# Experts of a routed block: all eight on every row, or rows sorted by expert into eleven slot tiles

**Profile.** How to read it: one execution, slowest core, us unless ns; L and a number is a source line. 1 busy time by engine, 2 the same in 40 slices (tenths; PEclk the granted TensorE clock), 3 DMA queues, 4 the chain that set the end, 5 groups by cost and what they waited for, 6 DMA issues and landing times.

```text
span 235.1 us, 4708 instructions
## 1 busy us (share of the span) xinstructions
PE 182.1 (77%) x1732; PEld 139.2 (59%) x1732; DVE 187.0 (80%) x419; ACT 110.9 (47%) x215; POOL 114.2 (49%) x124
## 2 busy tenths in 40 slices
PE   0696999869996899975999159956579999985900
PEld 0584765658565786655875049945477577763700
DVE  2677699987899977999479997796966467997991
ACT  3338955475543765437365350452353654544210
POOL 1067599004960049800920463465312367877871
PEclk9999999999999799999799758999976999999785
DMA  5998202600056000420020002034341611000001
GB/s 161 310 356 305 101 3 54 262 0 3 3 177 225 0 0 0 129 96 0 17 73 0 0 0 70 22 107 162 121 149 39 214 59 43 8 0 22 0 22 45
DMA packets 14224, 19.74 MB, mean 84 GB/s; under 512 B 1257, under 2 KB 11625, under 8 KB 14209
## 3 DMA queue, kind: packets, MB, share of 16 engines
q1 hardware_dynamic: 13312, 17.86, 22.7%
q0 software_dynamic: 608, 1.58, 2.0%
q10 hardware_dynamic: 288, 0.11, 0.2%
HBM read 11.16 MB, written 6.82 MB: 76 GB/s over the span
## 4 chain that ended last, share of the span: by engine, by line
DVE 48%; PE 28%; issue 8%; ACT 5%; DMA 5%; POOL 3%; SPq 0%; DVEq 0%; ACTq 0%; POOLq 0%
DVE at L1027 11%; PE bank L355 6%; DVE ews_lo L892 5%; PE bank L356 5%; PE bank L357 5%; PE bank L410 3%; DVE qf L1042 3%; PE bank L418 2%; PE bank L422 2%; DMA ctx_sb<-in_ctx_t 2%; DVE st L898 2%; DVE vv L1051 2%; DMA scratch_sh<-kf 2%; DVE at L1030 2%; DVE ctx_lo L892 1%
## 5 line engine op out<-in xcount | busy, mean ns | idle before, releaser
L1027 DVE RECIPROCAL at<-at 128x512 f32<-128x512 f32 x8 | 26.7, 3343 | 0.0
L1310 POOL TENSOR_TENSOR xnT_lo<-full,xnT_hi 128x512 fp32r<-128x512 f32 x10 | 12.7, 1287 | 14.6 <-ACT full L676 14.6
L703 ACT ACTIVATE ctx_hi<-at 128x512 fp32r<-128x512 f32 x8 | 5.0, 631 | 28.5 <-DVE at L1030 28.5
L1323 POOL TENSOR_SCALAR ctx_hi<-ctx_sb 128x1024 fp32r<-128x1024 f32 x3 | 3.2, 1055 | 31.5 <-PE bank L410 31.5
L1291 POOL TENSOR_TENSOR rs_cur<-ve,neg_half 128x4 f32<-128x4 f32 x8 | 9.7, 1212 | 14.9 <-issue 9.4
L355 PE MATMUL bank<-wo_hi,ctx_hi 128*128 128x256 f32 x32 | 10.7, 335 | 6.6 <-DVE ctx_lo L892 6.6
L1042 DVE TENSOR_SCALAR qf<-bank,cols_sb 128x512 f32<-128x512 f32 x16 | 11.3, 746 | 5.2 <-PE bank L410 5.2
L369 PE MATMUL bank<-ident_sb,xn 128*128 128x128 f32 x64 | 10.5, 316 | 6.1 <-ACT full L676 5.1
L725 ACT ACTIVATE qf<-bank,cols_sb 128x512 f32<-128x512 f32 x16 | 10.2, 692 | 9.6 <-PE bank L410 9.6
L434 PE MATMUL bank<-qf,kvd 128*32 128x512 f32 x128 | 14.6, 595 | 0.2 <-DVE kvd L1082 0.2
L355 PE MATMUL bank<-ews_hi,kT_hi 128*128 128x512 f32 x32 | 14.0, 438 | 0.6 <-DVE kf L1144 0.6
(11 more groups left out here) (237 smaller groups left out, 650.6 us busy)
## 6 DMA issues: line engine op xcount, KB each, us to landing
ew_st<-in_ew SPq DMA_DIRECT2D x4, 768.0 KB, 4.6
scratch_x<-xs SPq DMA_DIRECT2D x4, 512.0 KB, 4.3
scratch_sh<-kf SPq DMA_DIRECT2D x4, 512.0 KB, 3.0
out<-kf SPq DMA_DIRECT2D x4, 512.0 KB, 3.0
xs<-in_x SPq DMA_DIRECT2D x1, 1536.0 KB, 11.3
ctx_sb<-in_ctx_t SPq DMA_DIRECT2D x3, 512.0 KB, 4.8
x_cur<-xs SPq DMA_DIRECT2D x3, 512.0 KB, 4.0
ctx_sb<-in_ctx_t SPq DMA_DIRECT2D x2, 256.0 KB, 5.3
```

What stands on the lines that cost most here:

```text
L1027: dve.reciprocal(at[:, c, :], at[:, c, :]).then_inc(rden_ready, 1)
L1310: pool.tensor_tensor(pair[1][:, m, :], full[:, m, :], pair[0][:, m, :].bitcast(F32), ALU.subtract)\
```

**Timings so far.**

- time, median of 3 runs: 237.69 us (236.37 to 241.25)
- time of the profiled execution: 236.91 us
- its span: 235.1 us
- PE (TensorE) busy: 182.1 us, 77%
- DVE (VectorE) busy: 187.0 us, 80%
- ACT (ScalarE) busy: 110.9 us, 47%
- POOL (GpSimd) busy: 114.2 us, 49%

**Task.**

```
x_moe = x[index_b, index_t]                                # 512 rows of 256
expert_scores = sigmoid(x_moe @ eg_w.T + eg_b)             # 8 experts
top1_idx = argmax(expert_scores + exp_bias, axis=-1)
h1 = einsum('md,ehd->meh', x_moe, ew1) + eb1               # hidden size 128
h2 = einsum('md,ehd->meh', x_moe, ew2) + eb2
z = ln(silu(h1) * h2, sel_ln_g, sel_ln_b)
out_all = einsum('meh,edh->med', z, ew3) + eb3
expert_out = take_along_axis(out_all, top1_idx)            # one expert of eight
final_out = shared_out.at[index_b, index_t].set(
    shared_moe_out + expert_out * expert_w)
```

**Change tried.** The choice is turned into a place for each row. Matmuls against a triangular matrix and a matrix of ones count, for each row, how many rows before it chose the same expert, and how many chose each expert in all. VectorE makes a slot number of it: every expert has its own whole tiles of 128 slots, at most 4 + 8 - 1 = 11 tiles in all. GpSimd scatters the normed rows to these slots in a DRAM buffer that was filled with zeros, SyncE loads the slot tiles, and each tile is transposed, split and put through the one expert that owns it; its weights' column is read from a register on TensorE. The results are stored to a second DRAM buffer, GpSimd gathers them in the order of the rows, VectorE weighs and adds, and GpSimd scatters the rows to the output. The order of the shared FFN's pieces around it changes too, and the routing step moves ahead of some of them.

```diff
     M = MT * P
     EC = ew.shape[1]
     ECB = EC // NB
+    NS = MT + E - 1
...
     scratch_x1 = nc.dram_tensor("scratch_x1", (N, D), F32).ap()
     scratch_sh = nc.dram_tensor("scratch_sh", (N, D), F32).ap()
+    scratch_in = nc.dram_tensor("scratch_in", (NS * P, D), F32).ap()
+    scratch_out = nc.dram_tensor("scratch_out", (NS * P, D), F32).ap()
...
+            si, so = by_tile(scratch_in), by_tile(scratch_out)
+            sp.wait_ge(moe_consts, 2)
+            sp.dma_start(si, zero_sb[:].unsqueeze(1).to_broadcast([P, NS, D])).then_inc(zeroed, 16)
             with sp.Fori(1, NB) as b:
                 store_x1(b)
-            with sp.Fori(0, NB) as b:
+            def store_ffn(b):
                 sp.wait_ge(sh_ready, 2 * b + 4)
                 sp.dma_start(s2[:, bass.ds(b * T, T), :], sh).then_inc(sh_stored, 16)
                 sp.wait_ge(yo_ready, 2 * b + 4)
                 sp.dma_start(o[:, bass.ds(b * T, T), :], yo).then_inc(out_stored, 16)
+            with sp.Fori(0, NB - 1) as b:
+                store_ffn(b)
+            sp.wait_ge(slotted, 16 * MT)
+            sp.dma_start(slot_in[0][:, 0:2, :], si[:, 0:2, :]).then_inc(in_slots_0, 16)
+            sp.dma_start(slot_in[0][:, 2:8, :], si[:, 2:8, :]).then_inc(in_slots_2, 16)
+            sp.dma_start(slot_in[1][:, 0:NS - 8, :], si[:, 8:NS, :]).then_inc(in_slots_8, 16)
+            store_ffn(NB - 1)
+            for n in range(3):
+                last = min(4 * n + 4, NS)
+                sp.wait_ge(rows_out, last)
+                sp.dma_start(so[:, 4 * n:last, :], slot_out[n][:, 0:last - 4 * n, :]).then_inc(y_stored, 16)
             sp.wait_ge(scattered, 16 * MT)
...
+            z_t(2)
+            ffn_down(2)
+            rank, total = bank[5][:, 64:64 + MT * E].rearrange("p (t e) -> p t e", t=MT), bank[5][:, 128:128 + E]
...
+            pe.wait_ge(oh_ready, 1)
+            pe.matmul(rank, tri_sb[:], oh[:], start=True, stop=False)
+            for t in range(MT - 1):
+                pe.matmul(rank[:, t + 1:MT, :], ones_f[:], oh[:, t, :].unsqueeze(1).to_broadcast([P, MT - 1 - t, E]),
+                          start=False, stop=(t == MT - 2))
+            for t in range(MT):
+                last = pe.matmul(total, ones_f[:], oh[:, t, :], start=(t == 0), stop=(t == MT - 1))
+            last.then_inc(pe_rank, 1)
+            z_t(3)
+            ffn_down(3)
+            def slot_t(j):
+                if j in (0, 2, 8):
+                    pe.wait_ge({0: in_slots_0, 2: in_slots_2, 8: in_slots_8}[j], 16)
+                if j >= 2:
+                    pe.wait_ge(xs_hi, j - 1)
                 for k in range(KD):
-                    last = mm3(bank[j][:], cut(xgT2, ALL, k, tok(t)), cut(ew2, ALL, k * EP + j), k == 0, k == KD - 1)
+                    last = pe.transpose(bank[j % 2][:, k * P:(k + 1) * P], in_rows_of(j)[:, k * P:(k + 1) * P], ident_sb[:])
+                last.then_inc(pe_xs, 1)
+            def expert_up(j, at_):
+                if j >= 3:
+                    pe.wait_ge(hzm_ready, j - 2)
+                dst, i = bank[5 + j % 3][:, 0:2 * H], j % 4
+                pe.matmul(dst, owner24[:, j, :], eb3p[:, 0:2 * H], start=True, stop=False)
+                pe.wait_ge(xs_ready, j + 1)
+                for k in range(KD):
+                    w = tuple(a[:, bass.ds(at_ + k * E * 2 * H, 2 * H)] for a in ew_flat)
+                    last = mm3(dst, cut(xsT2, ALL, k, slice(i * P, i * P + P)), w, False, k == KD - 1)
                 last.then_inc(pe_hm, 1)
...
-            def expert_down(t):
-                pe.wait_ge(zTm_ready, t + 1)
-                for j in range(EP):
...
-                    mm3(down_bank[u][:], cut(zTm2, ALL, t % 2), cut(ew2, ALL, KD * EP + j), True, True)\
-                        .then_inc(pe_ym, 1)
...
+            def z_expert_t(j):
+                pe.wait_ge(znm_ready, j + 1)
+                if j:
+                    pe.wait_ge(zm_hi, j)
+                pe.transpose(bank[4][:, 0:P], znm[:, j % 2, :], ident_sb[:]).then_inc(pe_zm, 1)
+            def expert_down(j, at_):
+                if j >= 2:
+                    pe.wait_ge(rows_out, j - 1)
+                dst = bank[2 + j % 2][:, 0:D]
+                pe.matmul(dst, owner24[:, j, :], eb3p[:, 2 * H:2 * H + D], start=True, stop=False)
+                pe.wait_ge(zm_ready, j + 1)
+                mm3(dst, cut(zTm2, ALL, j % 2), tuple(a[:, bass.ds(at_ + KD * E * 2 * H, D)] for a in ew_flat), False, True)\
+                    .then_inc(pe_ym, 1)
...
-            z_expert_t(0)
-            for t in range(MT):
-                if t + 2 < MT:
-                    for j in range(EP):
-                        expert_up(t + 2, j)
-                expert_down(t)
+            pe.wait_ge(owner_ready, 2)
+            pe.wait_ge(hz_ready, 2 * NB)
+            pe.wait_ge(yo_ready, 2 * NB + 2)
+            pe.wait_ge(sh_ready, 2 * NB + 2)
+            pe.wait_ge(z_hi, NB)
+            weights_at = [pe.value_load(ew_at[0:1, j:j + 1], min_val=0, max_val=(E - 1) * 2 * H) for j in range(NS)]
+            slot_t(0)
+            slot_t(1)
+            for j in range(NS + 3):
+                if j < NS:
+                    expert_up(j, weights_at[j])
+                if j + 2 < NS:
+                    slot_t(j + 2)
+                if 2 <= j < NS + 2:
+                    z_expert_t(j - 2)
+                if j >= 3:
+                    expert_down(j - 3, weights_at[j - 3])
...
-            def pick_hidden(t):
-                pick(t, lambda j: bank[j], pe_hm, part_h, hs_ready, h_pick)
-            def pick_down(t):
-                pick(t, lambda j: down_bank[EP * t + j], pe_ym, part_y, fin_ready, y_pick)
...
+            def slot_evac(j):
+                i = slice((j % 4) * P, (j % 4) * P + P)
+                src = bank[j % 2][:, 0:D].rearrange("p (k q) -> p k q", k=KD)
+                act.wait_ge(pe_xs, j + 1)
+                if j >= 4:
+                    act.wait_ge(pe_hm, j - 3)
+                    act.wait_ge(xs_ready, j - 3)
+                act.activation(xsT2[0][:, :, i], src, ACT.Copy)
+                act.activation(xs_full[:, :, i], src, ACT.Copy).then_inc(xs_hi, 1)
+            def expert_gate(j):
+                act.wait_ge(pe_hm, j + 1)
+                if j >= 2:
+                    act.wait_ge(hum_ready, j - 1)
+                act.activation(sgm[:, j % 2, :], bank[5 + j % 3][:, 0:H], ACT.Sigmoid).then_inc(sgm_ready, 1)
+            def expert_z(j):
...
+                act.activation(zfm[:, j % 2, :], bank[4][:, 0:P], ACT.Identity, bias=col(C_EB), scale=col(C_EG))
+                act.activation(zTm2[0][:, j % 2, :], bank[4][:, 0:P], ACT.Identity, bias=col(C_EB), scale=col(C_EG))\
                    .then_inc(zm_hi, 1)
...
+            slot_evac(0)
+            slot_evac(1)
+            for j in range(NS + 2):
+                if j < NS:
+                    expert_gate(j)
+                if j + 2 < NS:
+                    slot_evac(j + 2)
+                if j >= 2:
+                    expert_z(j - 2)
...
             step[0] = 0
             dve.wait_ge(xg_in, 16 * MT)
             for t in range(MT):
...
-            shared_out(1, (1,))
+            swiglu_norm(1, False)
+            rows_lo(NB + 3)
             dve.wait_ge(rsg_ready, 1)
...
-            shared_out(NB - 1)
+            rank, total = bank[5][:, 64:64 + MT * E].rearrange("p (t e) -> p t e", t=MT), bank[5][:, 128:128 + E]
+            step[0] = 0
+            dve.wait_ge(pe_rank, 1)
+            link(slot_step, dve.tensor_tensor(gt[:], bcl(total, MT), bc(cols_sb[:, C_THR:C_THR + MT], E), ALU.is_gt))
+            link(slot_step, dve.reduce_sum(tiles[:], gt[:], AX_X))
+            link(slot_step, dve.tensor_tensor(below[:], bc(tiles[:], E),
+                                              cols_sb[:, C_LESS:C_LESS + E * E].rearrange("p (a b) -> p a b", a=E), ALU.mult))
+            link(slot_step, dve.reduce_sum(first[:], below[:], AX_X))
+            link(slot_step, dve.scalar_tensor_tensor(slot_e[:], bc(first[:], MT), float(P), rank, ALU.mult, ALU.add))
+            link(slot_step, dve.tensor_tensor(slot_e[:], slot_e[:], oh[:], ALU.mult))
+            link(slot_step, dve.reduce_sum(slot_f[:], slot_e[:], AX_X))
+            dve.tensor_copy(slot[:], slot_f[:]).then_inc(slot_ready, 1)
+            link(slot_step, dve.tensor_tensor(past[:], bcl(cols_sb[:, C_J:C_J + NS], E), bc(first[:], NS), ALU.is_ge))
+            link(slot_step, dve.reduce_sum(owner[:], past[:], AX_X))
+            dve.tensor_scalar(ew_at[:], owner[:], 1.0, float(2 * H), ALU.subtract, ALU.mult).then_inc(owner_ready, 1)
+            dve.tensor_scalar(owner24[:], owner[0:3 * E, :].unsqueeze(2).to_broadcast([3 * E, NS, P]),
+                              cols_sb[0:3 * E, C_EXP:C_EXP + 1], None, ALU.is_equal).then_inc(owner_ready, 1)
+            shared_out(2)
+            expert_biases()
+            shared_out(3)
             dve.wait_ge(swt_ready, 2)
...
```

(178 more changed lines are left out.)

253 lines of the change are left out of this document (36 added, 217 removed).

**After the run.** Run time went up by 12.1%.

| | before | after |
|---|---|---|
| time, median of 4 runs | 239.47 us | 265.87 us |
| ratio | | 1.1207, 95% interval 1.1121 to 1.1292 |
| profiled execution, its span | 236.91 us, 235.1 us | 265.17 us, 263.3 us |

The change makes the kernel 28.6 us slower. The first part of the page of the kernel after: busy time, share of the span, instructions.

What follows compares the result with a forecast made beforehand. The prediction took the kernel, once the choice is known, to be bound by the experts' stage, a dense TensorE stream. Choice at 178, first tile 194, tiles to 236, end near 257 us: forecast 257 us, 80% range 246 to 269.

Steps and rivals of the forecast that it cites:

- steps in series: Before the first tile and after the last up product: added work on the path, about 15 us and over 20 us.
- about 15 us: Before the first tile: ranks, four scatters and landing, load, transpose and split, partly behind the last shared FFN.
- The tiles: Expert loop: eleven slot tiles at 3.5 to 4 us each, about 42 us, from 194 to 236 us.
- 3.5 to 4 us a tile: Each slot tile on TensorE: nine weight matmuls of 256 columns at 0.28 us, two bias matmuls, three transposes.
- TensorE's saving: Expert products: eleven tiles at about 42 us replace 61 us of matmuls, saving TensorE roughly 20 us.
- 61 us for 144 matmuls: Experts' stage of the kernel before: TensorE busy time, 512 columns at some 0.42 us each.
- Behind the last up product: Kernel's end: norm to copy about 7 us, store 3, four gathers 6 to 7, last sum and scatter about 5.
- The sum: Whole kernel: choice at 178, first tile 194, tiles to 236, span end near 257; about 258 with 2 us outside.
- no slower: Whole kernel: 3 us a tile, routing 6 us earlier, shared work hiding most; end near 235 us; within 2% 7%, faster 5%.

**Why the forecast held in its direction and missed in two of its sizes.**

**The main cause.** The change was forecast to be slower because it puts steps in series in front of the first expert product and behind the last one, and it is slower for that reason: the change costs 28.6 us (ratio 1.1207), and with those steps taken away (constants instead of register loads, slot tiles loaded without waiting for the scatters, the last shared batch's low part made before the scatters, no way back through DRAM) the kernel took 245.35 us. That is 20.6 of the 28.6 us; three tiles fewer took off another 6.3 us. All products of the kernel before can be formed without knowing the choice, and TensorE was busy for 40.6 of the 45.3 us between the choice and its last product; after the change it is busy for 9.0 of the 28.2 us between the choice and the first tile.

**The step that failed: "about 15 us" before the first tile.** The forecast put the first tile at 194 us, 16 us behind the choice; it came at 206.9 us, 28.2 us behind it. The list of ranks, scatters, load and transpose was right piece by piece (a scatter 1.05 us, landing 2.5 us, a load 2.7 us), and the first slot rows were there at 195.9 us, 17 us behind the choice; but they were not what held the first tile. Two things were left out. The eleven loads of weight addresses into TensorE's registers were not in the sum at all: they run in TensorE's own queue behind the last wait and take 9.06 us. With constants in their place the kernel took 257.83 us, 8.2 us less, and the front shrank from 28.2 to 19.5 us. And the shared FFN did not hide the way to the slots: its last down product waited 8.7 us for a GpSimd step that stands behind the four scatters, so that the two ran one after the other. Moving both (the low part ahead of the scatters, the loads ahead of the waits) brought 5.2 us, 261.07 us; there the product waited 5.3 us for VectorE instead. The new order of the shared FFN also left two of its down products until the choice was made or later, where the kernel before had one: its last rows were ready at 184.4 us before, at 197.85 us after, and still only at 195.4 us with the steps in series taken away.

**The tiles: forecast 42 us to the last up product, measured 33 us (206.9 to 239.7).** The price of 3.5 to 4 us a tile was made from the mean recorded duration of a 256-column matmul, 0.28 us. Pipelined matmuls overlap in the records, and their distance is what counts. TensorE's timeline of the kernel after (start, duration), inside one tile at the full clock (2.4 GHz) and one at the lower (1.2 GHz):

```profile
214.28 0.28 PE L398 MATMUL bank<-ews_hi,xnT_lo 128*128 x1
214.40 0.28 PE L399 MATMUL bank<-ews_lo,xnT_hi 128*128 x1
...
216.96 0.42 PE L399 MATMUL bank<-ews_lo,xnT_hi 128*128 x1
217.17 0.41 PE L397 MATMUL bank<-ews_hi,xnT_hi 128*128 x1
```

They follow each other every 0.12 us or every 0.21 us, less than half and half of what the records give one. The Trainium skill, "TensorE: Matmul & The Clock Gate", section "Back-to-back issue gap", gives as the isolated gap of a single matmul columns over 2.4 GHz plus 2.5 ns, or columns over 1.2 GHz: by it 0.109 and 0.213 us for 256 columns, and in this trace, a stream in which each matmul loads its own weights, the lower clock agrees and the full one is near. From 221 to 228 us, mostly at the lower clock, TensorE was itself the limit (busy for 7.00 of 7 us); where it ran at the full clock, GpSimd set the pace of the tiles. Its timeline of one tile (start, duration):

```profile
230.37 0.60 POOL L1419 TENSOR_TENSOR rsm<-vem,neg_half 128x1 f32<-128x1 f32 x1 [0.81 <-DVE vem L1256]
230.95 0.72 POOL L1414 TENSOR_TENSOR xnT_lo<-full,xnT_hi 128x256 fp32r<-128x256 f32 x1
231.63 0.45 POOL L1423 TENSOR_TENSOR ctx_lo<-kf_sum,ctx_hi 128x128 fp32r<-128x128 f32 x1
232.07 0.47 POOL L1401 TENSOR_SCALAR xs<-qf,cw 128x256 f32<-128x256 f32 x1
232.63 0.73 POOL L1404 TENSOR_TENSOR xs<-xs,qf 128x256 f32<-128x256 f32 x1
233.31 0.55 POOL L1419 TENSOR_TENSOR rsm<-vem,neg_half 128x1 f32<-128x1 f32 x1
```

Three steps for the tile and two of the rows' base sum, 2.9 us from one inverse root (rsm) to the next without a gap. With three of the eleven tiles left out the tiles' stretch was 7.2 us shorter, 2.4 us a tile.

**TensorE's saving.** Forecast were some 20 us less work; its busy time went from 182.1 to 183.5 us. The same overlap was in the forecast's figure for the kernel before, 61 us for 144 matmuls of 512 columns at some 0.42 us each, more than the 47 us from the first of them to the end of the last. TensorE's timeline of the kernel before (start, duration):

```profile
193.10 0.40 PE L355 MATMUL bank<-ews_hi,kT_hi 128*128 128x512 f32 x1
193.33 0.40 PE L356 MATMUL bank<-ews_hi,kT_lo 128*128 128x512 f32 x1
```

At 0.23 us apart, 144 of them are some 34 us, an estimate from these starts. After the change there are 99 of half the width, whose recorded durations add up to 37 us instead of 61, but biases and transposes per tile came in, and a good part of them ran at the lower clock (0.72 granted in the tiles' part, 0.95 over the expert products before), where starts lie further apart.

**Behind the last up product: forecast "over 20 us" (236 to 257), measured 23.6 (239.7 to 263.3).** The way back, that is, the store and the four gathers, is in series with the end: without it the kernel took 259.43 us, 6.3 us less. The terms of the sum were right here: 7.2 us to the last copy of a tile's result (about 7 forecast), 2.5 for the store (3), 5.4 from there to the first scatter of the output (6 to 7 for the gathers).

**The sum.** The front was 12 us short and the tiles 9 us too long; the second error hid most of the first, so that the time came as near as it did is luck in its two largest terms. The span of the profiled execution ended 6 us later than the sum had it, and the time of 265.87 us lies 9 us over the forecast of 257 (the sum had named 2 us outside the span, the forecast left them out), within its range of 246 to 269. The way to "no slower" that the forecast named (first tile at 186 us, 3 us a tile, nothing lost at the ends) was not near: even with the steps in series taken away the first tile came at 196.2 us, behind the shared FFN's last rows (195.4 us) and a load of slot tiles (196.1 us), and the eleven tiles kept the time at 245.35 us. With three tiles fewer as well it was 238.47 us, a ratio of 1.0099 (1.0048 to 1.0150) to the kernel before.

**What stays open.** Whether the loads can be hidden altogether (ahead of the last shared down product, in its wait) was not tried, nor the base sums on another engine than GpSimd, nor the old order of the shared FFN with sorted rows. What the trip to the slots costs by itself no run shows: loaded from other rows, without a wait for the scatters, the first slot tiles landed no sooner (196.1 against 195.9 us). Where the remaining 1% lies no run shows.

**What to carry to other kernels.**

Sorting work by a choice made on the chip makes every product wait for the choice; the products that it saves have to be worth more than the whole way from the choice to the first sorted tile plus the way back, here 28 and 17 us. Before pricing such a way by its DMAs, list what stands in each engine's own queue ahead of the first product: address loads and a step of the other branch held the first product here, while the first slot rows lay ready 11 us before it (195.9 against 206.9 us). Count the tiles that hold no rows as well: eleven cover any choice, and by the reference the default input fills six. Price a pipelined matmul by the distance of starts in the timeline, not by the mean duration of its group.

**What the runs showed of the hardware.**

- Eleven loads of a register from on-chip memory took 9.06 us in TensorE's queue, and 0.45 us remained with constants: (9.06 - 0.45) / 11 = 0.78 us each. The profile shows no instruction for them, only "issue" time. The addressing by a register itself showed no cost: at the full clock matmuls of 256 columns start 0.12 us apart with register addresses (214.28 and 214.40 us in the kernel after) and with constants (217.22 and 217.34 us in that run).
- TensorE's granted clock was low at the start of the tiles' part, then full, then low again (stretches of the kernel after):

```profile
206.90:214.00 7.10, 5.85 (x23) 4.32 (x23) 1.64 (x7) 2.91 (x10) 2.68 (x4) 0.56 0.00 0
...
221.00:228.00 7.00, 7.00 (x31) 5.25 (x31) 3.36 (x14) 3.27 (x10) 4.99 (x8) 0.59 0.16 52
228.00:235.00 7.00, 5.67 (x38) 4.09 (x36) 4.66 (x19) 4.16 (x14) 6.10 (x12) 1.00 0.24 82
...
242.10:246.90 4.80, 4.18 (x14) 2.57 (x13) 1.75 (x4) 1.62 (x4) 1.34 (x4) 0.50 0.32 109
```

From 221 to 228 us, mostly at 1.2 GHz, TensorE is busy all the time and gets 31 matmuls done; from 228 to 235 us, at 2.4 GHz, it does 38 and has time to spare. The kernel before had 0.95 over its expert products, with TensorE busy for 40.6 of 45.3 us. That the idle front brought the lower clock is not shown: with the steps in series taken away and a front of 17 us, the tiles' part had 0.82 with eleven tiles but 0.67 with eight.
